# Moving normalisation, down rounding and one product between engines, reordering weight visits and copies, and loading row scales earlier in an eight-core layer kernel

## The diff under test

The normalisation of rows in attention blocks 1 to 6 goes from VectorE to ScalarE, with the bias `nmr` (minus mean times rstd) computed on VectorE; the first eight rows stay on VectorE. The order of the weight visits is changed, and the plan of how many are done by each step no longer stops while the mean of the up weights is formed. In the gate/up rounds the copies of product 7 come ahead of the SiLU of the first quarter; the product that finishes that quarter goes from VectorE to GpSimd; the rounding of w_down goes from VectorE to ScalarE. The additions of x into the scratch tensor on GpSimd's queue end at round 57 instead of 63, with two in each of rounds 32 to 37. The row scales and the first residual tiles are loaded at rounds 60 and 61, and scaled on ScalarE at round 62, where they were loaded and scaled at the start of the down stage.

```diff
@@ -68,12 +68,13 @@
             put(GATE, 1, g, j, load=False)
         for u, k in ((5, 11), (6, 6), (7, 8)):
             put(UP, 0, u, k)
-        for g, k, u, j in ((8, 9, 0, 7), (9, 10, 1, 11), (10, 6, 2, 9), (11, 8, 3, 10)):
-            put(GATE, 1, g, k)
-            put(UP, 0, u, j, keep=True)
-        for u, k in ((0, 7), (1, 11), (2, 9), (3, 10)):
+        for u, k in ((0, 7), (1, 9), (2, 10), (3, 11)):
+            put(UP, 0, u, k, keep=True)
+        for u, k in ((8, 6), (9, 8), (10, 6), (11, 8)):
+            put(GATE, 1, u, k)
+        for u, k in ((0, 7), (1, 9), (2, 10), (3, 11)):
             put(UP, 1, u, k, load=False)
-        for u, k in ((4, 11), (5, 9), (6, 10), (7, 11), (8, 10), (9, 11), (10, 10), (11, 11)):
+        for u, k in ((4, 9), (5, 10), (6, 11), (7, 9), (8, 10), (9, 11), (10, 10), (11, 11)):
             put(UP, 1, u, k)
         for mat in (GATE, UP):
             for u in range(12, 16):
...
@@ -155,8 +156,8 @@
                     self.scaled.add(mat)
                     finish.append(mat)
             n = (max(0, s - 5) if s < 22 else (17, 18, 19, 20)[s - 22] if s < 26 else
-                 20 + -(-(s - 25) * 24 // 17) if s < 43 else 44 if s < 46 else
-                 44 + -(-(s - 45) * 12 // 14) if s < 60 else s - 3)
+                 20 + -(-(s - 25) * 20 // 14) if s < 40 else s + 1 if s < 44 else
+                 44 + -(-(s - 43) * 12 // 16) if s < 60 else s - 3)
             self.steps.append((first, self.visits_to(n), begin, finish))
         assert self.visited == 60, self.visited
         self.rounds = []
...
@@ -337,7 +339,7 @@
         act_s1, act_v, act_u3 = sem("act_s1"), sem("act_v"), sem("act_u3")
         dve_c11, dve_c12, dve_c22 = sem("dve_c11"), sem("dve_c12"), sem("dve_c22")
         act_g = {k: sem(f"act_silu{k}") for k in (11, 12, 21, 22)}
-        hid = {11: sem("dve_h11"), 12: sem("pool_h12"), 22: sem("dve_h22")}
+        hid = {11: sem("pool_h11"), 12: sem("pool_h12"), 22: sem("dve_h22")}
         dve_h21, dve_amax, dve_qs = sem("dve_h21"), sem("dve_amax"), sem("dve_qscale")
         act_q = [sem("act_qA"), sem("act_qB")]
         pool_q = [sem("pool_qA"), sem("pool_qB")]
...
@@ -365,6 +367,12 @@
             else:
                 e.wait_ge(act_abs, plan.abs_no[v])
 
+        def normed(e, i):
+            if i < 8:
+                e.wait_ge(dve_norm, i + 1)
+            else:
+                e.wait_ge(act_norm, i - 7)
+
         def wait_row(e, n):
             if n >= 3:
                 if n - 3 in ring.landed:
...
@@ -625,11 +633,11 @@
                 e.wait_ge(pool_dt, n + 3)
                 e.tensor_tensor(p3, a12, p6, OP.subtract, saturate=False).then_inc(pool_dt, 1)
 
-            def hidden(r):
-                h = H[r % 5][:, 0, 512:1024]
-                e.wait_ge(act_g[12], r + 1)
-                e.wait_ge(dve_c12, 2 * r + 2)
-                e.tensor_tensor(h, h, Vu[r % 2][:], OP.mult).then_inc(hid[12], 1)
+            def hidden(r, k):
+                h = H[r % 5][:, 0, 0:512] if k == 11 else H[r % 5][:, 0, 512:1024]
+                e.wait_ge(act_g[k], r + 1)
+                e.wait_ge(dve_c11 if k == 11 else dve_c12, 2 * r + 2)
+                e.tensor_tensor(h, h, (s1[UP] if k == 11 else Vu[r % 2])[:], OP.mult).then_inc(hid[k], 1)
 
             def hidden_row(r, t):
                 e.wait_ge(act_q[t], r + 1)
...
@@ -671,29 +679,32 @@
                 if r >= 5:
                     hidden_row(r - 5, 0)
                 if r:
-                    hidden(r - 1)
+                    hidden(r - 1, 12)
                 if r >= 5:
                     hidden_row(r - 5, 1)
                 if 30 <= r <= 61:
                     down_weight_sums(2 * r - 60)
                     down_weight_sums(2 * r - 59)
-                add_x(r)
+                hidden(r, 11)
+                if r < 58:
+                    add_x(r)
+                if 32 <= r < 38:
+                    add_x(r + 26)
+                if r == 60:
+                    e.wait_ge(dve_xq, NT)
+                    for t in range(2):
+                        e.wait_ge(xc_in[t], 16 * PAIRS)
+                    e.wait_ge(dp_out, 16 * (PAIRS - 2))
+                    load_scales(0)
+                    load_scales(1)
+                if r == 61:
+                    e.wait_ge(hx_sum, 16 * 64)
+                    for k in range(4):
+                        load_residual(k)
             hidden_row(59, 0)
-            hidden(63)
+            hidden(63, 12)
             hidden_row(59, 1)
-            for r in range(60, 62):
-                hidden_row(r, 0)
-                hidden_row(r, 1)
-            e.wait_ge(dve_xq, NT)
-            for t in range(2):
-                e.wait_ge(xc_in[t], 16 * PAIRS)
-            e.wait_ge(hx_sum, 16 * 64)
-            for n in range(4):
-                load_residual(n)
-            e.wait_ge(dp_out, 16 * (PAIRS - 1))
-            load_scales(0)
-            load_scales(1)
-            for r in range(62, 64):
+            for r in range(60, 64):
                 hidden_row(r, 0)
                 hidden_row(r, 1)
             e.wait_ge(dp_out, 16 * PAIRS)
...
@@ -727,9 +738,12 @@
                     e.scalar_tensor_tensor(n2[:], n1[:], -0.5, ve[:], OP.mult, OP.mult).then_inc(dve_newton, 1)
                     e.wait_ge(dve_newton, n + 4 + 3 * k)
                     e.scalar_tensor_tensor(y, n2[:], 1.5, y, OP.add, OP.mult).then_inc(dve_newton, 1)
+                e.wait_ge(dve_newton, n + 11)
+                e.scalar_tensor_tensor(nmr[:, 4 * b:4 * b + 4], mv[:, 4 * b:4 * b + 4, 0], -1.0, y, OP.mult,
+                                       OP.mult).then_inc(dve_newton, 1)
 
             def norm(i):
-                e.wait_ge(dve_newton, 11 * (i // 4 + 1))
+                e.wait_ge(dve_newton, 12 * (i // 4 + 1))
                 wait_row(e, i)
                 e.tensor_scalar(tr[i % 3][:], xin[i % 4][:], mv[:, i, 0:1], rstd[:, i:i + 1], OP.subtract,
                                 OP.mult).then_inc(dve_norm, 1)
...
@@ -854,13 +868,8 @@
                 e.tensor_reduce(acc[:, 32 + k:33 + k], wsum[0][:, 0:SUMS[k][1]], AX.X, OP.add,
                                 apply_absolute_value=True).then_inc(dve_dabs, 1)
 
-            def down_round(u):
-                e.wait_ge(wds_in[u % 2], 16 * ((22 if u % 2 else 23) + u // 2 + 1))
-                e.wait_ge(dve_mscale, 15)
-                e.tensor_scalar(wds[u % 2][:], wds[u % 2][:], wsc[:, 16:17], MAGIC, OP.mult, OP.add).then_inc(dve_dround, 1)
-
             def down_clip(u):
-                e.wait_ge(dve_dround, u + 1)
+                e.wait_ge(act_dround, u + 1)
                 if u >= 2:
                     e.wait_ge(wd_out[u % 2], 16 * (u // 2))
                 low = wds[u % 2][:].bitcast(I16).rearrange("p (q n two) -> p q n two", q=4, two=2)[:, :, :, 0]
...
@@ -907,11 +916,11 @@
                 e.wait_ge(pe_p[4], 2 * r + 2)
                 e.tensor_tensor(h, pb[2 + r % 2][:], h, OP.mult).then_inc(dve_h21, 1)
 
-            def hidden(r, k):
-                h = H[r % 5][:, 0, 0:512] if k == 11 else H[r % 5][:, 1, 512:1024]
-                e.wait_ge(act_g[k], r + 1)
-                e.wait_ge(dve_c11 if k == 11 else dve_c22, 2 * r + 2)
-                e.tensor_tensor(h, h, (s1 if k == 11 else U3)[UP][:], OP.mult).then_inc(hid[k], 1)
+            def h22(r):
+                h = H[r % 5][:, 1, 512:1024]
+                e.wait_ge(act_g[22], r + 1)
+                e.wait_ge(dve_c22, 2 * r + 2)
+                e.tensor_tensor(h, h, U3[UP][:], OP.mult).then_inc(hid[22], 1)
 
             def hidden_max(r):
                 for k in (11, 12, 22):
...
@@ -1035,8 +1044,6 @@
                     newton(1)
                 if b == 0 and 1 < m < 6:
                     norm(4 + m - 2)
-                if 0 < b < NB - 1 and m < 4:
-                    norm(4 * (b + 1) + m)
                 if b == 0 and m in (6, 7):
                     stats(8 + 2 * m - 12)
                     stats(8 + 2 * m - 11)
...
@@ -1094,8 +1101,6 @@
                 if 4 <= r <= 26:
                     down_sum(2 * r - 8)
                 if 30 <= r <= 61:
-                    down_round(2 * r - 60)
-                    down_round(2 * r - 59)
                     down_clip(2 * r - 60)
                     down_clip(2 * r - 59)
                 if r == 63:
...
@@ -1108,7 +1113,6 @@
                     hidden_scale(i - 1)
                 c22(r, GATE)
                 c22(r, UP)
-                hidden(r, 11)
                 if nxt and n == 0:
                     x_norm(nxt, 1)
                 if r < 2:
...
@@ -1177,6 +1181,12 @@
                              pb[bank][:].rearrange("p (c n) -> p c n", c=4), AF.Copy, bias=0.0,
                              scale=1.0).then_inc(act_turn, 1)
 
+            def norm(i):
+                e.wait_ge(dve_newton, 12 * (i // 4 + 1))
+                wait_row(e, i)
+                e.activation(tr[i % 3][:], xin[i % 4][:], AF.Identity, bias=nmr[:, i:i + 1],
```

(40 more changed lines are left out.)

## The computation

```python
xn = layernorm(x)                                   # x: 8 x 4096 x 1024, f32
g, v, d = xn @ Wg + bg, xn @ Wv + bv, xn @ Wd + bd  # 1024 x 1024 each
a = 0.001 + 0.998 * sigmoid(d)
h[t] = a[t] * h[t-1] + sigmoid(g[t]) * tanh(v[t])   # linear scan over the 4096 tokens

def weight_quant(w):    # ternary, scaled by the mean magnitude
    s = 1 / clip(mean(abs(w)), 1e-5)
    return clip(round(w * s), -1, 1) / s
def act_quant(x):       # eight bits, scaled by each row's maximum
    s = 127 / clip(max(abs(x), axis=-1), 1e-5)
    return clip(round(x * s), -128, 127) / s
bitlinear = lambda x, w: act_quant(x) @ weight_quant(w).T

gate = silu(bitlinear(xn, w_gate))                  # w_gate, w_up: 4096 x 1024
up = bitlinear(xn, w_up)
out = x + h + bitlinear(gate * up, w_down)          # w_down: 1024 x 4096
```

## Where the time went without the edit

| | before |
|---|---|
| times of three runs | 1870.98 us median, 1786.14 to 1892.3 us |
| profiled execution, its own time | 1783.0 us |
| its span, slowest core | 1781.5 us (cores 1736.4 to 1781.5) |
| busy: PE, DVE, ACT, POOL | 1559.5, 1288.9, 888.3, 516.1 us |
| chain that ended last | PE 52%, DMA 15%, DVE 14%, issue 8%, SPq 4%, ACT 3%, POOL 2% |
| TensorE matmuls: attention, gate/up, down | 349.5, 946.8, 406.6 us |
| GpSimd product of two 128x512 tiles | 1376 ns each, 64 of them |
| row scales loaded, scaled and used | after round 61's hidden rows, at the start of the down stage |

### Profiler output for the unedited kernel

One profiled execution on the slowest core, in us unless ns is written; L12 is line 12 of the kernel. 1 busy time (PEld: TensorE's weight loads), 2 busy tenths in 40 slices (PEclk: granted clock), 3 DMA queues, 4 the chain that ended last, 5 costly groups with the idle time before them and its releaser, 6 DMA issues.

```text
span 1781.5 us, 30805 instructions; the slowest of 8 cores (1736.4 to 1781.5 us)
## 1 busy us (share of the span) xinstructions
PE 1559.5 (88%) x8870; PEld 869.5 (49%) x8870; DVE 1288.9 (72%) x1869; ACT 888.3 (50%) x1244; POOL 516.1 (29%) x716
## 2 busy tenths in 40 slices
PE   4899967886788889999998989898956399999998
PEld 2344433332333334444443334343415288888887
DVE  4766978789887778998998989998851444454543
ACT  4677855555556667877675666665631100000000
POOL 0222212222113322333555555555521100101000
PEclk9999988988899999999999999999978699999999
DMA  9998686266347876785677777786799888899872
GB/s 299 291 309 262 195 275 186 84 186 208 119 85 151 147 122 143 162 165 112 140 164 140 118 132 164 148 155 121 91 188 197 167 187 168 155 189 174 173 168 72
DMA packets 303157, 298.94 MB, mean 168 GB/s; under 512 B 197648, under 2 KB 238992, under 8 KB 302480
## 3 DMA queue, kind: packets, MB, share of 16 engines
q1 hardware_dynamic: 282320, 244.39, 59.1%
q0 software_dynamic: 20096, 52.44, 15.7%
q10 hardware_dynamic: 576, 0.15, 0.0%
HBM read 177.35 MB, written 91.24 MB: 151 GB/s over the span
## 4 chain that ended last, share of the span: by engine, by line
PE 52%; DMA 15%; DVE 14%; issue 8%; SPq 4%; ACT 3%; POOL 2%; DVEq 1%; ACTq 0%; POOLq 0%
PE pb L1432 25%; PE pb L1478 21%; PE pb L1515 6%; DMA scr_wd<-comb 5%; DMA wsum<-wdown 3%; DVE hx L1023 3%; SPq L468 3%; DMA scr_q<-qtr 2%; DMA xnT<-tr 2%; DVE sg L1016 1%; DVE Wg L783 1%; DMA bc<-scr_dp 1%; DMA Wd<-scr_wd 1%; DVE Wu L783 1%; DVE bn L710 1%
## 5 line engine op out<-in xcount | busy, mean ns | idle before, releaser
L1432 PE MATMUL pb<-Wg,xc 128*128 128x512 fp8e4 x1792 | 475.2, 389 | 80.0 <-ACT U3g L1236 42.0
L1432 PE MATMUL pb<-Wu,xc 128*128 128x512 fp8e4 x1792 | 471.6, 387 | 4.1 <-DVE U3u L893 4.1
L1515 PE MATMUL pb<-xnT,Wa 128*128 128x512 bf16 x1536 | 349.5, 389 | 8.1 <-ACT sg L1307 4.6
L1432 PEld LDWEIGHTS pb<-Wg,xc 128*128 128x128 f16 x1792 | 175.2, 99 | 310.0 <-issue 114.6
L1432 PEld LDWEIGHTS pb<-Wu,xc 128*128 128x128 f16 x1792 | 178.1, 99 | 226.1 <-issue 22.6
L642 POOL TENSOR_SCALAR qtr<-H 128x1024 f16<-128x1024 f32 x128 | 135.7, 1060 | 463.1 <-ACT H L1259 351.7
L1252 ACT ACTIVATE H<-H,dxg 128x512 f32<-128x512 f32 x192 | 138.4, 721 | 235.6 <-DVE H L882 94.9
L1478 PE MATMUL pb<-B,Wd 128*128 128x256 f16 x2048 | 231.0, 274 | 17.4 <-DMA Wd<-scr_wd 14.8
L1515 PEld LDWEIGHTS pb<-xnT,Wa 128*128 128x128 bf16 x1536 | 151.9, 100 | 191.4 <-issue 25.4
L1478 PEld LDWEIGHTS pb<-B,Wd 128*128 128x128 fp8e4 x2048 | 200.6, 98 | 43.0 <-issue 18.9
L1478 PE MATMUL pb<-T,Wd 128*128 128x256 f16 x1536 | 175.6, 275 | 38.1 <-ACT o L1273 38.1
(11 more groups left out here) (101 smaller groups left out, 1915.3 us busy)
## 6 DMA issues: line engine op xcount, KB each, us to landing
xin<-x SPq DMA_DIRECT2D x64, 512.0 KB, 7.5
scr_q<-qtr SPq DMA_DIRECT2D x128, 256.0 KB, 5.8
slot<-wup SPq DMA_DIRECT2D x28, 1024.0 KB, 7.1
slot<-wgate SPq DMA_DIRECT2D x24, 1024.0 KB, 14.0
scr_hT<-hx POOLq DMA_DIRECT2D x64, 256.0 KB, 5.9
scr_hT<-xT POOLq DMA_DIRECT2D x64, 256.0 KB
wds<-wdown SPq DMA_DIRECT2D x64, 256.0 KB
hy<-scr_hT POOLq DMA_DIRECT2D x64, 256.0 KB, 4.5
```

The lines of the kernel that those rows point to most:

```text
L1432: mm = e.matmul(pb[bank][:], xc[i % 2][:, X_SIDE[p], c * 128:(c + 1) * 128], w[:, W_SIDE[p], c * 512:(c + 1) * 512], start=(c == 0 and p i ...
L1515: mm = e.matmul(bank[:], Wa[:, t * 1024 + c * 128:t * 1024 + (c + 1) * 128], xnT[b % 2][:, c, :], start=(c == 0), stop=(c == 7))
```

## Forecast, written ahead of the run

It took VectorE to bound attention, TensorE and its waits for copies the gate/up rounds, and the row-scale broadcast the transition. Savings of 15 + 22 + 16 = 53 us from 1783.0 us gave 1730 us, range 1695 to 1772.

## Timing with the edit

Slower: a run takes 6.0% more time than it did.

The changed kernel is slower. Its ratio to the kernel before is 1.0605 (95% interval 1.055 to 1.066); the profiled execution took 1896.85 us, with a span of 1895.3 us on its slowest core (1856.0 to 1895.3), against 1783.0 us and 1781.5 us before. The undisturbed executions of the changed kernel took 1894.0 to 1896.9 us, those of the kernel before, here and beside the experiments, 1775.5 to 1805.2 us; times of executions in which the cores of a die ran at a lower granted clock are left out throughout.

The account below looks back on a forecast made before the run.

Parts of the forecast that it names:

- Gate/up rounds: In the 64 gate/up rounds: of TensorE's 37.1 us waiting for product 7's copies, 22 us would go.
- The forecast way of losing time: In gate/up rounds: GpSimd's product too late for the next copy of product 1, 1840 us; chance of slower 0.09.
- The rounding on ScalarE: In 32 gate/up rounds: the down rounding, 0.73 us each, leaves VectorE; counted within the rounds' 22 us.
- Attention: In the attention stage: about 16 normalisations leave VectorE where it is the limit, 19 us; counted as 15 us gained.
- Transition: Between gate/up and down: scales loaded during rounds 60 to 62 remove 16 of the broadcast's 16.53 us.

## Review

### Why the prediction was wrong

The prediction was 53 us less than 1783 us; the time became 114 us more. **The main cause is that the change delayed one DMA by some two microseconds, into the issue of another.** GpSimd's queue held, in every gate/up round, an accumulating DMA that adds x to the scan in the scratch tensor. The product moved to GpSimd was put ahead of it. In one round of four, the first of each pair of row tiles, the addition then went out 0.42 us ahead of the 1 KB store of row scales instead of 2.6 us (in the later rounds mostly 0.7 us behind it instead of 0.5 us ahead), and for the 12 us that follow, in rounds 4 to 24 on the mean of all cores, the DMA engines moved 29 GB/s instead of 91. The w_down load issued next took 22 to 24 us; ScalarE waited for it in order, and TensorE for ScalarE. With only the additions issued elsewhere, the changed kernel fell from 1896.9 to 1803.2 us (1821.6 to 1824.1 us in three more executions); with only the addition held until the store in the kernel before, that one rose from 1783.0 to 1888.2 us; without twelve of the sixteen stores, the changed kernel took 1740.3 us.

Point by point:

- **Gate/up rounds, forecast 22 us shorter: measured 126.2 us longer. This is the step that failed.** Its mechanism was right where it was looked for: TensorE's waits for the copies of product 7, 42.0 us over the whole run, vanished. But the sum priced the moved instructions only by their engines' time. It took no account of what GpSimd's queue carried behind the new product, and put the effect on the transfers at nothing, although the chain before already held three w_down loads of 18 to 20 us, each right behind a store of row scales. The loads became the limit: ScalarE's waits for them were 154.4 us over the stage, 15.5 before. The 22 us were wrong for a second reason: with the product back on VectorE, and the two transfers mostly as far apart as before, the stage still took 882.1 us on the mean of the cores, 15.6 us longer than before. On its slowest core TensorE waited 34.2 us for the copies of product 6 (12.3 before) and 27.4 us for a sum on VectorE (0.3 before): the wait that was removed was replaced by others.
- **The forecast way of losing time was the wrong one.** It held that the product on GpSimd would come too late for the next round's copy of product 1, which would take 1840 us. ScalarE's wait for it was 6.2 us from 900 to 1300 us. The culprit was named, the product on GpSimd, but not its path: with the product back on VectorE the kernel took 1781.7 us, and with it left on GpSimd and only the additions moved, 1803.2 to 1824.1 us of the 1896.9.
- **The rounding on ScalarE** was counted as relief of VectorE. With the additions moved it made no difference that stands out (rounds 28 to 60 at 445.2 us on ScalarE, 440.7 on VectorE). With late loads the same rounds took 506.0 us with it on ScalarE and 483.4 on VectorE, a loss of 23 us: on ScalarE the load is awaited ahead of the copies that TensorE needs.
- **Attention, forecast 15 us: measured 4.4 us on the slowest cores, 7.2 us on the mean of eight** (first gate/up product at 439.7 instead of 446.9 us). The five variants of the changed kernel have the same attention stage and reach that point at 433.0 to 438.9 us, the variant of the kernel before at 449.2 us; that is 436.5 against 448.1 us on the mean, a gain of some 12 us. So the mechanism held; its size was a third of the forecast on the slowest cores and three quarters over all eight kernels. One unit in it was mis-read: 1.22 us is the longest of the 32 normalisations, whose median was 0.81 us, so that 16 of them are 13 us and not 19. From 60 to 450 us, TensorE's waits for a row normalised on VectorE fell from 42.8 us to none (the other 25 us lie at the start in both). Part of that came back as waits for ScalarE, now in line for more: 16.0 us for activations, where it had been 4.6, and 24.1 us at TensorE's turns and sums for the means, where it had been 1.3 (13.9 for rows to be copied out of PSUM, 6.7 for rows normalised on ScalarE, 3.5 at a mean).
- **Transition, forecast 16 us: measured 8.0 us** on the slowest cores (from the end of the last gate/up product to the end, on the mean of the cores: 451.1 and 457.1 us in the two kernels with the old order, 441.4 to 444.5 in the six with the new one). The broadcast of the row scales left the chain as forecast: ScalarE waits 4.3 us for it in all, where 16.53 us had lain on the chain. But the stall that it had ended, 38.1 us on TensorE, became a 29.2 us wait for an operand sum on VectorE, which needs the last turned hidden rows. What lay behind the removed wait was nearly as late.

How much the rounds gain from the reordered copies and the lighter VectorE, if no store disturbs them, was not measured cleanly: without most of the stores the gate/up stage took 846.2 us, 33.4 us less than before, but the kernel before has its own stores in that figure. With the product back on VectorE, and so the stores at the old distance, four rounds took 50.9 us between rounds 10 and 26, as before, and rounds 28 to 60 took 448.8 us, 21 us more than the 427.6 before. Which part of the change costs the later rounds that (the two additions in each of rounds 32 to 37, the rounding on ScalarE and additions that still came within 0.1 us of a store are candidates) was not tested with the product on VectorE.

The Trainium skill, "DMA: Bandwidth & Descriptors", says in its section "Rules for kernel authors" that a transfer whose last dimension is not contiguous "Lowers to one descriptor per element"; the trace agrees, with 272 packets for a store of 256 elements of four bytes. Its table under "Specifications" says that below 512 B a transfer becomes a read-modify-write in the DMA engine; no run here shows that step, only that four rounds were 2.2 to 5.0 us faster without the store than with it and no addition close by.

What stays open: by what mechanism the store and the addition slow each other (the full loss was seen with the addition issued from 0.42 us ahead of the store to 0.7 us behind it, and without the store it was gone; what happens in the DMA engines is not shown); why, in the later rounds, an addition 0.49 us ahead cost far less than one 0.24 us ahead (427.6 against 483.2 us for rounds 28 to 60); and why the rounds stayed above those of the kernel before with the additions moved away (320.8 against 311.9 us for rounds 4 to 28, 445.2 against 427.6 us for the later ones).

### What to carry to other kernels

Before an instruction is put into a queue, read what that queue issues behind it: a DMA delayed by two microseconds can meet another one, and every in-order engine that waits for a load then pays. A store of 1 KB by four-byte elements is not small: find such stores by their packets, not by their bytes, and make them fewer or keep other transfers away from them (both were tried here; a contiguous store was not). When the engines are less busy than before and the DMA engines are occupied at a low rate, look for what was issued together before blaming any engine.

### What the runs showed of the hardware

A 1 KB store of 256 four-byte elements made 272 packets. Four rounds with such a store and no addition close to it took 50.9 us (addition 2.6 us ahead) or 53.7 us (10 us or more away), where they took 48.7 us without the store. In the 12 us from the store's issue, over rounds 4 to 24 on all cores, the DMA engines moved 29 GB/s when an accumulating DMA of 256 KB was issued 0.42 us ahead of the store, 38 GB/s when it was issued 0.45 us behind it, and 91 and 95 GB/s in the two kernels where it was mostly issued 2.6 us ahead. A 368 KB load issued 0.47 us after the store took 22 to 24 us with the addition 0.42 us ahead. The store's packets took about 10 ns each; the load's 2,944-byte packets took 1954 ns on the mean, 471 ns in the kernel before.

TensorE's granted clock, a mean over the window that lies between its two levels, fell with the waits: from 1000 to 1150 us it was 0.97 before, with TensorE busy 135.62 of 150 us; 0.90 after, busy 119.00 us; and 1.00 without the stores, busy 146.16 us.
